# Two transfers for x0, another queue for the small array, and an earlier place for chunk 3's rows

### What does this kernel compute?

```python
x0 = h = inputs                       # (1024, 32, 64) over the whole chip, float32
for i in range(2):
    z = einsum('bhd,bmd->bhmd', h, x0).reshape(batch, H * 32, 64)
    out = relu(einsum('bcd,oc->bod', z, W[i]) + b[i][None, :, None])
    if i == 0:
        h = out[:, :64, :]            # to layer 1
        finals.append(out[:, 64:, :])
    else:
        finals.append(out)
return sum(concatenate(finals, axis=1), axis=-1)
```

### Which lines change?

x0 is no longer fetched by one transfer that reads the 32 rows twice, but by two transfers of 32 rows, one for each half of the 64 partitions, and ScalarE waits for both. The small array (biases, masks and the weights of the squares, 67 KB) is issued by ScalarE behind `picks`. The rows of chunk 3, whose slot is free from the beginning, are issued directly behind those of chunk 2, ahead of the wait for chunk 1's h.

```diff
-            twice = bass.AP(fields.tensor, 0, [[0, 2], [N, 32], [1, N]])
-            sp.dma_start(x0, twice).then_inc(x0_loaded, 16)
-            sp.dma_start(small_sb[:], small).then_inc(small_loaded, 16)
+            for half in range(2):
+                sp.dma_start(x0[32 * half:32 * half + 32], fields[0]).then_inc(x0_loaded, 16)
             for k, some in enumerate(W0_PIECES):
                 sp.dma_start(staged_w0[:, some], w0[:, some]).then_inc(w0_loaded[k], 16)
...
             load_q(2)
+            load_q(3)
             spread_h(1)
-            load_q(3)
...
             def copy_head_fields():
-                act.wait_ge(x0_loaded, 16)
+                act.wait_ge(x0_loaded, 2 * 16)
...
             act.dma_start(picks_sb, picks).then_inc(picks_loaded, 16)
+            act.dma_start(small_sb[:], small).then_inc(small_loaded, 16)
             copy_head_fields()
```

### Where does the old version spend its time?

The page is one execution under the profiler, slowest core; times in us unless marked ns, Lnnn a source line. Parts: engine busy times, 40 slices in busy tenths (PEclk is TensorE's granted clock), DMA queues, the critical chain, the costliest instruction groups (busy, mean ns, idle before and its releaser), DMA issues.

```text
span 268.1 us, 3088 instructions; the slowest of 8 cores (267.0 to 268.1 us)
## 1 busy us (share of the span) xinstructions
PE 256.4 (96%) x911; PEld 172.6 (64%) x911; DVE 230.9 (86%) x205; ACT 234.4 (87%) x486; POOL 234.5 (87%) x84
## 2 busy tenths in 40 slices
PE   7499889999999999999999999999999999999994
PEld 2244447676775858576675858677675858677772
DVE  1329988899999999999999999999999999987951
ACT  1367999999999998999899998999899999988921
POOL 1243799999999999999999999999999999998980
PEclk9779999999999999999999999999999999999999
DMA  6970757567371847547382847548382756042000
GB/s 138 303 248 11 160 194 161 193 133 221 77 221 69 183 159 161 193 105 230 86 199 88 184 169 161 191 95 221 99 205 89 165 189 138 19 103 63 0 0 10
DMA packets 12563, 37.76 MB, mean 141 GB/s; under 512 B 1410, under 2 KB 1986, under 8 KB 10754
## 3 DMA queue, kind: packets, MB, share of 16 engines
q1 hardware_dynamic: 12386, 37.27, 52.1%
q0 software_dynamic: 80, 0.13, 0.3%
q10 hardware_dynamic: 80, 0.16, 0.3%
HBM read 21.73 MB, written 0.10 MB: 81 GB/s over the span
## 4 chain that ended last, share of the span: by engine, by line
PE 60%; ACT 19%; DVE 12%; issue 5%; DMA 3%; ACTq 0%; DVEq 0%
PE out L599 16%; PE out L586 11%; PE out L585 11%; PE out L618 11%; ACT zh L289 7%; DVE z L457 6%; ACT out L307 5%; DMA p_sb<-fields 3%; PE out L621 2%; PE out L605 2%; PE out L604 2%; ACT p_ps L319 2%; PE out L529 2%; ACT zh L292 2%; ACT r L325 2%
## 5 line engine op out<-in xcount | busy, mean ns | idle before, releaser
L393 POOL TENSOR_TENSOR zl<-z,zh 128x1536 fp32r<-128x1536 f32 (+2 forms) x70 | 223.9, 3228 | 10.7 <-ACT zh L289 9.3
L457 DVE TENSOR_TENSOR z<-p_ps,q_sb 128x1536 f32<-128x1536 f32 (+1 forms) x63 | 121.6, 1931 | 7.8 <-PE out L599 5.5
L289 ACT ACTIVATE zh<-z 128x1536 fp32r<-128x1536 f32 (+2 forms) x70 | 95.3, 1370 | 8.5 <-DVE z L457 8.5
L585 PE MATMUL out<-zh,w1h 128*128 128x512 f32 x185 | 73.5, 397 | 0.0
L586 PE MATMUL out<-zh,w1l 128*128 128x512 f32 x185 | 73.1, 395 | 0.0
L618 PE MATMUL out<-zl,w1h 128*128 128x512 f32 x185 | 61.4, 439 | 0.7 <-POOL zl L393 0.7
L618 PEld LDWEIGHTS out<-zl,w1h 128*128 128x128 f32 x185 | 34.7, 188 | 17.5 <-issue 9.1
L599 PE MATMUL out<-z,w0f 128*128 128x512 f32 x98 | 44.3, 592 | 0.0
L586 PEld LDWEIGHTS out<-zh,w1l 128*128 128x128 f32 x185 | 34.8, 188 | 8.5 <-issue 0.2
L585 PEld LDWEIGHTS out<-zh,w1h 128*128 128x128 f32 x185 | 34.8, 188 | 8.4 <-issue 0.3
L307 ACT ACTIVATE out<-out,small_sb 64x64 f32<-64x64 f32 x128 | 35.0, 273 | 0.4
(11 more groups left out here) (62 smaller groups left out, 203.2 us busy)
## 6 DMA issues: line engine op xcount, KB each, us to landing
q_sb<-spread SPq DMA_DIRECT2D x14, 1280.0 KB, 9.2
p_sb<-h SPq DMA_DIRECT2D x60, 256.0 KB, 4.4
w1f<-w SPq DMA_DIRECT2D x4, 256.0 KB, 10.3
q_sb<-spread SPq DMA_DIRECT2D x1, 768.0 KB, 8.5
q_sb<-spread SPq DMA_DIRECT2D x1, 512.0 KB, 9.2
p_sb<-w SPq DMA_DIRECT2D x2, 128.0 KB, 7.0
p_sb<-w SPq DMA_DIRECT2D x1, 256.0 KB, 6.8
p_sb<-picks ACTq DMA_DIRECT2D x1, 160.0 KB, 4.1
```

The costliest lines, as they stand in the source:

```text
L289: nc.scalar.activation(zh[:, slot(item), some], z[:, slot(item), some], ACT.Copy).then_inc(zh_ready, 1)
L393: nc.gpsimd.tensor_tensor(zl[:, slot(item), some], z[:, slot(item), some], zh[:, slot(item), some].bitcast(F32), ALU.subtract).then_inc(zl ...
L457: nc.vector.tensor_tensor(z[:, slot(item), 0:n], p.unsqueeze(1).to_broadcast([P, n, N]), q[:, 0:n], ALU.mult).then_inc(z_ready, 1)
L585: nc.tensor.matmul(bank(item), wh[j], zh[:, slot(item), j], start=opens(item, j), stop=False)
```

### How fast was the old version?

| what | value |
|---|---|
| time, median of 3 runs | 269.96 us (269.85 to 270.26) |
| time of the profiled execution | 269.91 us |
| its span, slowest core | 268.1 us (cores 267.0 to 268.1) |
| TensorE busy | 256.4 us (96%) |
| VectorE, ScalarE, GpSimd busy | 230.9 (86%), 234.4 (87%), 234.5 us (87%) |
| first instruction that needs x0 | 8.68 us |
| q_sb rows of chunk 1, front part (768 KB): issue to landing | 8.5 us |
| quarters of w1 (256 KB each), first issued at 4.96 us: median from issue to landing | 10.3 us |
| p_sb from h of chunk 1: issues begin at | 26.48 us |
| q_sb rows of chunk 3: issue at | 29.87 us |
| DMA engines busy, 0 to 8.7 and 8.7 to 18.3 us | 0.74 and 0.95 |

### What was predicted before the run?

The prediction took x0's late arrival to bound the head and busy TensorE to pass the gain on: 269.96 - 2.4 = 267.6 us, with nothing for the other parts; range 266.2 to 269.6 us.

### Faster or slower?

New time over old: 1.0481, so slower.

| what | kernel before | changed kernel |
|---|---|---|
| time, median | 269.9 us (269.63 to 270.26, 4 runs) | 282.94 us (282.68 to 283.33, 4 runs) |
| ratio, with its 95% interval | | 1.0481 [1.0455, 1.0506] |
| profiled execution; span of its slowest core | 269.91; 268.1 us | 282.68; 280.9 us |
| first instruction that needs x0, slowest core | 8.68 us (core 5) | 4.13 us (core 3) |
| the same, over all eight cores | 7.54 to 8.68 us | 4.00 to 4.33 us |

A forecast was written before the change was run, and what follows sets the result against it.

The forecast's parts named there:

- What bounds the head: Start of the kernel: x0's transfer, 7.91 us from its issue, heads the chain of waits up to h's rounding at 19.23 us.
- How early x0 comes: x0's load: two plain transfers land between 5.5 and 7.5 us, likeliest 6.3, which is 2.4 us earlier.
- The cap of 3.3 us on the gain: ScalarE's rounding of w1's first quarter, ahead of h: ready at 15.9 us against 19.23, limiting the gain to near 3.3 us.
- The clock's rise: TensorE's mean granted clock, 0.64 from 8.7 to 18.3 us, may rise sooner; no gain for it in the sum.
- Whatever the head gives back should reach the end nearly whole: From 38 us on: TensorE is busy 61.76 of 62 us, so the head's 2.4 us should shorten the total nearly fully.
- Chunk 3's rows and the small array: Other two parts: neither gain nor loss from the rows, 1.28 MB; the small array is not needed before 11.64 us.
- The way to the slower side: x0 no earlier because of contention, chunk 3's rows filling the queue, p about 1 us late: 270.9 us; chance of slower 0.10.

The follow-up runs named there:

- without the warm-up: The changed kernel without the three products of zeros with which TensorE starts: 276.82 us, on a chip where the kernel before took 280.1 us.

### Why was the prediction wrong?

The prediction was 267.6 us, in a range of 266.2 to 269.6; 282.9 us was measured. The main cause of the measured outcome is a cut of TensorE's granted clock to 0.81, from 13 us to about 173 us, on at least one pair of cores in every execution, brought by the two transfers of x0. Cut cores needed 280.6 to 280.9 us, spared cores (those at a clock of 1.00) of the same execution 262.8 to 263.6 us, and the kernel before 267.0 to 268.1 us. So 4.3 us were gained and 17.5 us lost, which makes the 13 us between the kernels. With x0's two transfers as the only change, on a chip where the kernel before took 269.7 us, the time was 283.1 us with the same cut.

- **What bounds the head: right.** x0's transfer headed the chain, and the two plain transfers opened it. ScalarE began on x0 at 4.00 to 4.33 us on the eight cores, in place of 7.54 to 8.68.
- **How early x0 comes: mis-sized.** A landing at 6.3 us, 2.4 us earlier, was forecast. It was used 4.5 us earlier on the core that the forecast looked at, the slowest of the kernel before, and 3.5 us earlier in the median of the cores. That the doubled read itself was slow was right: with it put back and the small array still on the other queue, ScalarE began on x0 at 8.36 us on core 0; with the two transfers as the only change, on the same chip, at 4.33 us.
- **The cap of 3.3 us on the gain, from the first quarter of layer 1's weights: wrong.** It took the median landing of four quarters, 10.3 us after the issue, for that of the first, which was 9.2 us. In the changed kernel that quarter was also issued sooner, at 4.17 us, and landed 8.4 us later (core 3); it was rounded at 13.03 us, and h at 13.76 us. Over the eight cores h came 4.6 to 5.4 us earlier (median 4.8).
- **The clock's rise, put at nothing in the sum: missed.** The forecast said that it "may rise sooner". Eight layer-0 matmuls took 3.67 us in place of 5.52, and h gained 1.3 us more than x0 (4.8 and 3.5 us, medians). On spared cores 4.3 us were left at the end, more than the 2.4 us forecast. One place where a part of the rest went is on core 0, where ScalarE waited 1.3 us for chunk 2's rows.
- **"Whatever the head gives back should reach the end nearly whole": the step that failed.** It rested on TensorE being busy 61.76 of 62 us from 38 us on, in a row whose clock was 1.00, and took that clock for a constant that the change can't touch. It held on the spared cores, and they do not set the time. On a cut core the stretch from 100 to 140 us held 129 matmuls in place of 148, and such cores ended 17.5 us behind the spared ones, against 4.3 us that the head had gained.
- **Chunk 3's rows and the small array: right where it was measured.** These two parts alone gave 280.37 us against 280.15 us, ratio 1.0008 [0.9992, 1.0024], on a chip that cuts the kernel before too. On the kind of chip of the first result they were not timed alone; there the whole change took 283.46 us and x0's part 283.08.
- **The way to the slower side named the wrong mechanism:** x0 no earlier, and chunk 3's rows in the queue. x0 was earlier, and without these rows the cut was the same.

On two other chips the outcome has the other sign. The kernel before took 280.1 us on both; on one of them the changed kernel took 276.66 us, ratio 0.9878 [0.9848, 0.9909], on the other the two transfers of x0 alone 275.8 us. There the clock is cut to the same 0.81 in pieces of 3 to 15 us from about 50 us on, with and without the early x0, so the head's gain comes through. (The traces are of the changed kernel and of its parts; for the kernel before only the mean clock, 0.92 to 0.93 on cores 0 to 3, is on record.)

What is shown is that the two transfers of x0 bring the long cut on the first kind of chip: 15 of 15 executions with them were cut, and one of twelve without. That they do it by x0's early arrival is the natural reading, as nothing else was changed, but no run held the two transfers back to test it. A weaker sign comes from one of the two other chips: in both traces with the early x0, and not in the one without it, two cores were cut at about 14.6 us, for 4.1 and 4.5 us. The other chip's traces show no such cut. How an early x0 brings a cut was only argued. Core 4 of the kernel before and then of the changed kernel:

```profile
9.00:12.50 3.50, 2.76 (x7) 1.68 (x8) 2.22 (x5) 2.03 (x3) 1.06 (x2) 0.70 0.99 301
...
9.00:12.50 3.50, 3.50 (x9) 1.58 (x10) 2.75 (x4) 2.96 (x5) 0.12 (x1) 1.00 0.96 284
```

TensorE was busy 2.76 of 3.5 us at a mean clock of 0.70, and is busy 3.50 at 1.00. The DMA engines were 0.91 to 1.01 busy in both kernels from 8.7 to 18.3 us, but only the changed one had TensorE at its full level beside them until the cut; in the kernel before it was back there at 15.2 to 17.4 us. Against the load of the compute engines alone speaks that later, with all of them busy at a clock of 1.00, the kernel before was not cut in eleven of twelve executions on chips of this kind. Whether it is the full DMA engines, the sum of all engines' starts, or TensorE's unbroken run stays open, and so does why one pair is spared and another not. The Trainium skill, page "TensorE: Matmul & The Clock Gate", Part 1, "Seeing it yourself", tells of a peak-current limiter that takes a whole die to 13/16 of the clock once three of its cores run dense matmuls. The 0.81 agrees with 13/16. The rest does not: pairs of cores were cut, once 4 and 5 alone, and the kernel before ran dense matmuls on all eight cores at 1.00. The measurement decides.

### What carries over to other kernels?

When an edit removes idle time at the start of a kernel that keeps all engines busy on all cores, the granted clock of every core belongs in the comparison before the timeline does; a span split into two groups with one at a clock of 0.89 says that the gain is there and something else took it. Gain and loss should then be stated apart, here 4.3 us gained and 17.5 us lost. And before such a change is kept or thrown away it should be timed on more than one chip, since here its sign depended on the chip. A transfer that reads its source twice through a stride of zero was better made into two here: two of 64 KB landed 2.4 us after their issue, the doubled one of 128 KB after 6.8 to 7.9 us.

### What did the runs show that was not expected?

- A third level of TensorE's clock, 0.81, besides the half and the full one. Matmuls of float32 products (L599) start every 0.53 us under it and every 0.43 us at 1.00.
- It comes to pairs of neighbouring cores. On one kind of chip it comes once, for about 160 us; on two others in pieces of 15 us on cores 0 to 3 and of 3 to 7.5 us on cores 4 to 7, most of which begin at about 50 us. On one of these, two cores were cut at about 14.6 us as well, for 4.1 and 4.5 us, in the two traces with the early x0.
- The chips differ by 4% for the same kernel before: 269.7 to 269.9 us, and 280.1 us.
- The column of the granted clock says 1.00 from the start on, where weight loads of 0.34 us up to 5.0 us (and up to 11.7 us without the warm-up) show the half level. For the start of a kernel the durations are the better witness.
